# A decoder block on one core: the first group's projection goes first, the first batch gets its own table of places

## The chip, the cores and the metric

The kernel runs on one core of a Trainium2 chip. The metric is the device time of one execution in microseconds, the median of several runs.

## The reference

Eight batches of 512 tokens, width 512, 16 heads of 32:

```
x = x + Wo · attention(q = k = v = Wv · layernorm(x) + bv) + bo
x = x + attention(q = layernorm(x), k, v = halves of ctx, bias b, masked beyond a length)
x = x + W_down · (silu(W_gate · n) * (W_up · n)),  n = layernorm(x)
```

The feed-forward weights are integers divided by 127, with 1536 hidden channels. The mask adds -1e12 to the logits of keys at or beyond a batch's length. All is float32 in the reference.

## The kernel before, in words

Products that need more precision than one float16 are made of two: each operand has a high half (float16) and a low half (the float16 of what is left), and high x high, high x low and low x high are summed. ScalarE makes high halves (a cast with a scale) and VectorE low halves (scale, subtract).

Everything is written in one list of steps, made by `layout()` (L161 to L300). Every engine's program walks the list in order (`walk`, L542) and issues its own part of each step; semaphores join them. So the order of a step in the list is the order on each engine and on each DMA queue (SP's copies, and those that ScalarE issues). There are numbered slots: a batch has 64 slots of self-attention (one for each unit of 4 groups x 4 key tiles x 4 heads), 40 in the middle and 64 of cross-attention (`PHASE`, `MID`, `PERIOD`, L41 to L48). In a slot come, in this order, `maxima`, `probs`, steps after them, other steps, and feed-forward pieces. The tables of numbers at L49 to L80 say at which slot of a group each of its steps stands; all batches share them. The feed-forward of a batch runs in the slots of the next one, placed where `room` (L258 to L281) allows. Three PSUM banks (`work`) are handed out in list order (`Work`, L342).

A unit of attention is done twice. `maxima` (L724 on TensorE, L1077 on VectorE): scores of 128 queries against 512 keys into `score_a`, whose negative row maximum goes into `negmax`. They run 22 (self) or 30 (cross) units ahead. After a group's 16 units its maxima are transposed (L742), cast on ScalarE and copied by a DMA of ScalarE's queue (L917) as one more row into `q_stack`. `probs` (L748, L919): scores transposed with this row into `score_b`, exponentials on ScalarE into `probs`. `values` (L758) multiplies them with the values; GpSimd adds up four key tiles into `acc` (`sum_first`, `sum_third`, `sum_last`, L1189 to L1220), and `denom` (L780) sums over partitions.

In self-attention a group then goes `divide` (four reciprocals and a product, L1092), `fold` and `fold_lo`, `out_proj` (L807), `out_add`, `stats` and `rstd` (mean, variance, and on GpSimd the power -0.5), `scale`, `norm` (transposes), `norm_lo`. The copies `queries` (L655) put this into `q_stack` for cross-attention. The group is at the same time one of the four token tiles of the output.

`q_stack` and `k_stack` hold, for each group of four heads, three parts of 32 rows (high and low halves of q or k). They are filled from `pqT` by DMA, SBUF to SBUF: `fill_stack` (L574), three copies of 128 KB for each of q and k and each group.

The first batch. The list `first` (L283 to L295) has: statistics of x, the weights of the projection split into halves (ScalarE L861, VectorE L999, which waits for the six constants too, L1024), then for each token tile t scale, transposes, halves, and the projection `proj` (12 matmuls of 512 columns, L711), `proj_add` (bias, into `v_self`), `proj_t` (four transposes) and its halves into `pqT`. In between stands the splitting of Wo. Only after all four tiles come `stack_proj` for the four groups (SP L630, ScalarE L868) and `tables` (L1003, nine small VectorE steps for mask and bias rows). SP's first queue entries are x, four constant rows, the weights `wvT` (L598), then biases, positions and lengths (L599 to L604), then x again for the residual, Wo and the context's values.

`weights` and `to_half` (L251 to L253) load the 12 pieces of the feed-forward weights (768 KB each, SP) and convert them to float16 (ScalarE L992), at slots 3 + 7c and 9 + 7c of the first batch.

Of the kernel before, what the change touches and what calls it, by code (L numbers as in the profile page):

```python
# [8 lines left out]
F32 = mybir.dt.float32  # L9
# [6 lines left out]
P = 128  # L16
# [4 lines left out]
G = 4  # L21
# [27 lines left out]
LEAD = {SA: 22, CA: 30}  # L49
Q_LAST_TILE = (1, 2, 3)  # L50
LAG = 2
LATE = 3

DENOM = {SA: (24, 24, 24, 23), CA: (25, 23, 24, 24)}
DIVIDE = (24, 27, 25, 23)
DIVIDE_STEP = (1, 0, 0, 1)
FOLD = (29, 31, 27, 28)
OUT_AT = (32, 33, 30, 31)
OUT_ADD = (37, 37, 36, 33)
STATS2 = (39, 37, 37, 35)  # L60
SCALE2 = (41, 40, 39, 38)
NORM2 = (45, 42, 40, 40)
BACK = (29, 30, 28, 27)
EVAC = (17, 17, 17, 18)
SUM_FIRST = {SA: (10, 8, 8, 8), CA: (8, 8, 9, 7)}
THIRD = {SA: (12, 13, 11, 10), CA: (10, 12, 13, 12)}
SUM_LAST = {SA: (19, 16, 17, 15), CA: (16, 16, 15, 19)}

LOAD_X = 25
ADD_BO = (27, 30, 31, 35)  # L70
KEYS_AT = (7, 15, 25, 33)
STATS1 = (47, 50, 50, 51)
RSTD1 = 55
SCALE1 = (59, 61, 65, 66)

PROJ_AT = (13, 17, 21, 25)
NORM1 = (5, 7, 11, 14)
STATS3 = (79, 80, 81, 84)
SCALE3 = (83, 84, 86, 86)
NORM3 = (86, 86, 88, 88)  # L80
# [38 lines left out]
def max_slot(b, x, i):  # L119

    if x == SA:
        return sa_slot(b, i - LEAD[SA])
    return ca_slot(b, i - LEAD[CA] - (LATE if i < LEAD[CA] else 0))


def out_slot(g, k):


    return OUT_AT[g] + (k if g < 2 else k // 2)

# [30 lines left out]
def layout():  # L161
# [7 lines left out]
    for b in range(B):  # L169
        for x in (SA, CA):  # L170
            base = sa_slot(b, 0) if x == SA else ca_slot(b, 0)
            for i in range(PHASE):
                put(max_slot(b, x, i), UNIT_MAX, ("maxima", b, x, i))
                put(base + i, UNIT, ("probs", b, x, i))
            for g in range(G):
                at = max_slot(b, x, MAX_LAST[x][g]) + 1
# [5 lines left out]
                for kt in range(T):  # L182
                    put(at + HG * (kt | 1) + HG - 1 + LAG, AFTER, ("values", b, x, g, kt))
                put(at + EVAC[g], AFTER, ("evacuate", b, x, g))
                put(at + SUM_FIRST[x][g], OTHER, ("sum_first", b, x, g, 0), ("sum_first", b, x, g, 2))
                if SUMS[x][g] == "p":
                    for j in (0, 2):
                        put(at + THIRD[x][g] + j, OTHER, ("sum_third", b, x, g, j))
                put(at + SUM_LAST[x][g], OTHER, ("sum_last", b, x, g, 0), ("sum_last", b, x, g, 2))
                put(at + DENOM[x][g], AFTER, ("denom", b, x, g))  # L190
                if x == SA:
                    for q in range(T):
                        put(at + DIVIDE[g] + DIVIDE_STEP[g] * q, OTHER, ("divide", b, g, q))
                    put(at + FOLD[g], OTHER, ("fold", b, g))
                    put(at + FOLD[g] + 1, OTHER, ("fold_lo", b, g))
                    for k in range(KD):
                        put(at + out_slot(g, k), OTHER, ("out_proj", b, g, k))
                    put(at + OUT_ADD[g], OTHER, ("out_add", b, g))
                    put(at + STATS2[g], OTHER, ("stats", 2, b, g), ("rstd", 2, b, (g,)))
                    put(at + SCALE2[g], OTHER, ("scale", 2, b, g))  # L200
                    put(at + NORM2[g], OTHER, ("norm", 2, b, g))
                    put(at + NORM2[g] + 1, OTHER, ("norm_lo", 2, b, g))
                else:
                    put(at + DENOM[x][g] + 1, AFTER, ("den_copy", b, x, g))
# [1070 lines left out]
```

## Time and profile before

| | |
|---|---|
| median of 3 runs | 1755.95 us (1755.38 to 1758.74) |
| the profiled execution | 1754.26 us, span 1752.5 us |
| mean granted TensorE clock | 0.976 |
| PE busy | 1622.2 us (93%) |
| VectorE (DVE) busy | 1217.8 us (69%) |
| ScalarE (ACT) busy | 989.4 us (56%) |
| GpSimd (POOL) busy | 1150.0 us (66%) |

The profile shows one execution. Its rows name the line of the kernel, the engine, the operation, what it writes and from what. "Idle before" is the time in which an engine stood ahead of a group, with what released it. Times in the rows count from the span's first instruction. SPq and ACTq are the DMA instructions that SP and ScalarE issue; the transfers themselves run later on 16 shared DMA engines. The granted clock (PEclk) is TensorE's, 1.00 being 2.4 GHz and 0.50 being 1.2 GHz.

### The profile page before, as it was taken

The page shows a single profiled execution, that of the slowest core. Times are in us where ns is not written, and L with a number is a line of the kernel's source. Part 1 is how long each engine was busy: PE and PEld are TensorE (multiplying, and loading weights), DVE is VectorE, ACT ScalarE, POOL GpSimd, SP SyncE. Part 2 cuts the span into 40 slices and gives each one's busy share as a digit, 9 for nine tenths or more (in the row PEclk, how much of TensorE's full clock was granted, in tenths as well). Part 3 has the DMA queues.
Part 4 walks back from the last instruction along what each step waited for, and adds up shares of the span by engine and source line. Part 5 has one row for each costly group of instructions (what it writes and reads, how often), then busy time and mean ns, then how long its engine had stood idle before and what let it go on. Part 6 is the DMA issues. An engine that isn't in the chain of part 4 may idle for free.

```text
span 1752.5 us, 34367 instructions
## 1 busy us (share of the span) xinstructions
PE 1622.2 (93%) x13184; PEld 873.8 (50%) x13184; DVE 1217.8 (69%) x2203; ACT 989.4 (56%) x1903; POOL 1150.0 (66%) x809
## 2 busy tenths in 40 slices
PE   4876999999999999999999999999999999999899
PEld 2232335564465545654455644655456544554366
DVE  4766668785777668686687867776686857867242
ACT  2573667446663566636674566735676366745532
POOL 0491688647793598917896477935989178955931
PEclk9786999999999999999999999999999999999999
DMA  6643152103412044111421034110441123210000
GB/s 167 163 130 93 20 108 68 48 16 55 123 34 52 9 75 120 45 31 29 105 78 45 17 55 124 33 53 8 75 120 46 31 32 79 72 44 16 1 13 25
DMA packets 109397, 107.84 MB, mean 62 GB/s; under 512 B 38297, under 2 KB 87833, under 8 KB 108209
## 3 DMA queue, kind: packets, MB, share of 16 engines
q1 hardware_dynamic: 105458, 103.80, 24.0%
q10 hardware_dynamic: 3776, 1.84, 0.8%
q8 instruction: 105, 1.72, 0.4%
q14 instruction: 58, 0.48, 0.1%
HBM read 46.58 MB, written 8.41 MB: 31 GB/s over the span
## 4 chain that ended last, share of the span: by engine, by line
PE 71%; DVE 13%; issue 6%; POOL 4%; ACT 3%; DMA 2%; ACTq 0%; SPq 0%; POOLq 0%; DVEq 0%
PE work L833 17%; PE score_a L740 11%; PE score_b L756 9%; PE work L851 7%; PE attn L768 6%; DVE negmax L1084 6%; PE attn L774 5%; PE work L816 4%; PE work L711 4%; PE work L788 4%; DVE work L1099 2%; ACT probs L940 2%; PE work L699 2%; POOL acc L1212 1%; DVE actT L1060 1%
## 5 line engine op out<-in xcount | busy, mean ns | idle before, releaser
L1084 DVE TENSOR_REDUCE negmax<-score_a 128x1 f32<-128x512 f32 x1024 | 674.3, 683 | 272.0 <-PE score_a L740 267.2
L940 ACT ACTIVATE probs<-score_b 128x512 f32<-128x512 f32 x1024 | 585.2, 597 | 318.6 <-PE score_b L756 297.1
L740 PE MATMUL score_a<-k_stack,q_stack 99*128 99x512 f16 (+1 forms) x1024 | 396.7, 395 | 64.8 <-DVE negmax L1084 47.3
L756 PE MATMUL score_b<-q_stack,k_stack 100*128 100x512 f16 (+1 forms) x1024 | 391.6, 386 | 26.7 <-ACT probs L940 22.9
L1195 POOL TENSOR_TENSOR acc<-probs 128x1024 f32<-128x1024 f32 x128 | 299.9, 2365 | 127.1 <-PE work L788 104.9
L1235 POOL TENSOR_TENSOR hid<-hraw,hid 128x256 f16<-128x256 f32 x192 | 128.9, 672 | 207.1 <-ACT hid L986 207.1
L1219 POOL TENSOR_TENSOR acc<-acc,probs 128x1024 f32<-128x1024 f32 x112 | 263.0, 2361 | 0.0
L1212 POOL TENSOR_TENSOR acc<-acc,probs 128x1024 f32<-128x1024 f32 x112 | 261.6, 2359 | 0.0
L740 PEld LDWEIGHTS score_a<-k_stack,q_stack 99*128 99x128 f16 (+1 forms) x1024 | 99.9, 98 | 271.4 <-DVE negmax L1084 156.3
L833 PE MATMUL work<-x3T,wg 128*128 128x256 f16 x1536 | 200.2, 273 | 4.3 <-DVE actT L1060 4.3
L833 PE MATMUL work<-x3T,wu 128*128 128x256 f16 x1536 | 199.5, 273 | 0.0
L851 PE MATMUL work<-wd,hid 128*128 128x512 f16 x768 | 183.6, 379 | 0.0
L833 PEld LDWEIGHTS work<-x3T,wg 128*128 128x128 f16 x1536 | 148.5, 98 | 55.4 <-DVE actT L1060 10.5
L833 PEld LDWEIGHTS work<-x3T,wu 128*128 128x128 f16 x1536 | 149.4, 98 | 39.6 <-issue 2.1
L756 PEld LDWEIGHTS score_b<-q_stack,k_stack 100*128 100x128 f16 (+1 forms) x1024 | 99.8, 98 | 132.5 <-ACT probs L940 62.9
L1140 DVE SCALAR_TENSOR_TENSOR th<-th,work 128x256 f32<-128x256 f32 x192 | 79.8, 416 | 114.4 <-ACT th L981 114.4
L1173 POOL TENSOR_TENSOR rs<-mv,powers 128x1 f32<-128x1 f32 (+2 forms) x56 | 37.2, 664 | 149.1 <-DVE mv L1053 148.9
L774 PE MATMUL attn<-probs,v_self 128*32 128x128 f32 x4096 | 128.4, 278 | 0.0
L895 ACT ACTIVATE xn<-res,off,rs 128x512 f32<-128x512 f32 x64 | 67.6, 1070 | 103.8 <-POOL off L1181 103.8
L774 PEld LDWEIGHTS attn<-probs,v_self 128*32 128x32 f32 x4096 | 112.7, 138 | 24.6 <-issue 18.4
L768 PE MATMUL attn<-probs,v_ctx 128*32 128x512 f32 x1024 | 124.4, 604 | 0.0
L1099 DVE RECIPROCAL work<-work 128x128 f32<-128x128 f32 x128 | 115.5, 936 | 7.8 <-PE work L788 7.8
(82 smaller groups left out, 1713.1 us busy)
## 6 DMA issues: line engine op xcount, KB each, us to landing
k_stack<-pqT SPq DMA_DIRECT2D x192, 128.0 KB
q_stack<-pqT SPq DMA_DIRECT2D x84, 128.0 KB
xin<-in_x SPq DMA_DIRECT2D x32, 256.0 KB, 7.7
res<-in_x SPq DMA_DIRECT2D x8, 1024.0 KB, 5.3
v_ctx<-in_ctx SPq DMA_DIRECT2D x8, 1024.0 KB, 6.2
keyT<-in_ctx_kT SPq DMA_DIRECT2D x32, 256.0 KB, 3.1
out<-res SPq DMA_DIRECT2D x32, 256.0 KB, 2.3
q_stack<-actT SPq DMA_DIRECT2D x96, 64.0 KB
```

Of the source, the lines that this page charges most:

```text
L740: nc.tensor.matmul(score_a[:, n % 2, :], q_stack[0:K_MAX[x_], g, j, P * t:P * (t + 1)], k_stack[0:K_MAX[x_], g, j, :], start=True, stop=Tr ...
L756: nc.tensor.matmul(score_b[:, n % 2, :], k_stack[0:rows, g, j, P * kt:P * (kt + 1)], q_stack[0:rows, g, j, :], start=True, stop=True).then ...
L768: last = nc.tensor.matmul(attn[DH * j:DH * (j + 1), :], head_values(x_, kt, g, j), probs[:, kt, j, :], start=kt == 0, stop=kt == T - 1)
L774: last = nc.tensor.matmul(attn[DH * i:DH * (i + 1), P * j:P * (j + 1)], head_values(x_, kt, g, j), probs[:, kt, j, P * i:P * (i + 1)], sta ...
L833: last = nc.tensor.matmul(bank_of(key)[:, HALF * half:HALF * (half + 1)], wt[:, k, P * m:P * (m + 1)], x3T[:, a, k, HALF * hf:HALF * (hf + ...
L851: last = nc.tensor.matmul(bank_of(key), hid[:, a, m, P * tt:P * (tt + 1)], wd[:, m, :], start=m == 0 and a == 0, stop=m == MH - 1 and a == 1)
L940: nc.scalar.activation(probs[:, kt, j, :], score_b[:, n % 2, :], ACT.Exp, scale=(1.0 / (SP_ * SP_ * DH ** 0.5), 1.0 / CA_SCORE)[x_]).then_ ...
L1084: nc.vector.tensor_reduce(negmax[:, g % 2, T * j + t:T * j + t + 1], score_a[:, n % 2, :], AX_X, ALU.max, negate=True).then_inc(max_done, 1)
L1099: nc.vector.reciprocal(part, part).then_inc(inverted, 1)
L1195: nc.gpsimd.tensor_tensor(acc[:, j:j + 2], probs[:, 0, j:j + 2], probs[:, 1, j:j + 2], ALU.add).then_inc(sums, 1)
L1212: nc.gpsimd.tensor_tensor(acc[:, j:j + 2], acc[:, j:j + 2], probs[:, 3, j:j + 2], ALU.add).then_inc(sums, 1)
L1219: nc.gpsimd.tensor_tensor(acc[:, j:j + 2], acc[:, j:j + 2], probs[:, 2, j:j + 2], ALU.add).then_inc(third_added, 1)
```

## The change

Six things.

1. Group 0's 128 columns of the projection are computed first, for all four tiles: steps `lead` 0 to 3 (12 matmuls of 128 columns each, into one bank), `lead_add` (one VectorE pass), `lead_t` (four transposes), a cast, `lead_lo`, and `stack_proj` of group 0. The later `proj` of the first batch has only the other 384 columns. `tables` moves up to right behind the splitting of the projection's weights. The projections of tiles 2 and 3 move into the first slots (from slot -22, where the maxima of group 0 start), and groups 1 to 3 are stacked at slots -16 and -10. The VectorE half of splitting Wo gets its own step behind `stack_proj` of group 0.
2. The load of `wvT` goes from the fourth place of SP's queue to the first of ScalarE's.
3. The numbers become two tables, `FIRST` for batch 0 and `PLACES` for the other seven; most numbers of both differ from the old ones by one or two slots, some by three or four.
4. `to_half` gets its own list of slots, `weights` stands six slots ahead of it.
5. The mean and variance steps: a third column of `mv` holds the epsilon, and two `tensor_reduce` (a negated maximum of one element, a sum of two) write `moment`, where two `tensor_scalar` worked in place.
6. Before the reciprocal of `back_r`, VectorE waits for its own product of the group before.

The tables that differ (SA / CA where a table has both; FIRST where it differs from PLACES):

| name | before, all batches | PLACES | FIRST |
|---|---|---|---|
| LATE | 3 | 3 | 0 |
| DENOM SA | 24,24,24,23 | 24,24,24,22 | 24,23,24,22 |
| DENOM CA | 25,23,24,24 | 22,23,23,24 | 22,23,22,24 |
| DIVIDE; STEP | 24,27,25,23; 1,0,0,1 | 24,28,26,23; 1,0,0,1 | 24,25,25,24; 2,0,0,1 |
| FOLD | 29,31,27,28 | 30,32,26,28 | 30,32,27,28 |
| OUT_AT | 32,33,30,31 | 33,34,31,31 | 33,34,30,31 |
| OUT_ADD | 37,37,36,33 | 37,39,36,33 | 38,39,36,33 |
| STATS2 | 39,37,37,35 | 39,39,37,35 | 39,40,39,35 |
| SCALE2 | 41,40,39,38 | 41,41,38,38 | 41,42,42,38 |
| NORM2 | 45,42,40,40 | 45,42,41,40 | 47,43,45,40 |
| BACK | 29,30,28,27 | 29,30,28,28 | 27,30,26,27 |
| EVAC | 17,17,17,18 | 17,18,20,19 | 17,17,22,18 |
| THIRD SA | 12,13,11,10 | 15,14,12,10 | 13,14,11,11 |
| KEYS_AT | 7,15,25,33 | 7,15,25,31 | 7,15,25,33 |
| STATS1; RSTD1 | 47,50,50,51; 55 | 47,52,53,53; 53 | 46,49,50,50; 54 |
| SCALE1 | 59,61,65,66 | 60,62,65,65 | 60,61,64,66 |
| PROJ_AT | 13,17,21,25 | 13,17,21,25 | 13,17,21,29 |
| NORM1 | 5,7,11,14 | 4,5,10,14 | 4,6,11,15 |

LOAD_X, ADD_BO, SUM_FIRST, CA's THIRD, SUM_LAST, STATS3, SCALE3 and NORM3 move by up to three slots too.

```diff
-LEVELS = (240, 310, 285, 300, 210, 290, 275, 225, 220)
+LEVELS = (235, 310, 285, 300, 210, 295, 275, 225, 220)
+TO_HALF = (9, 19, 34, 50, 63, 69, 76, 82, 88, 93, 105, 113)
-HOLD, HOLD_AT = 19, -4
+HOLD, HOLD_AT = 20, -4
...
+    at = min(slots)
+    for t in (2, 3):
+        for k in range(KD):
+            put(at + k // 2, OTHER, ("proj", 0, t, k))
+        put(at + 2, OTHER, ("proj_add", 0, t), ("proj_t", 0, t - 1), ("proj_lo", 0, t - 1))
+        at += 3
+    put(at, OTHER, ("proj_t", 0, T - 1), ("proj_lo", 0, T - 1))
+    put(at, OTHER, ("stack_proj", 0, 1))
+    put(at + 6, OTHER, ("stack_proj", 0, 2), ("stack_proj", 0, 3))
...
-    first += [("weight_v",), ("scale", 1, 0, 0), ("scale", 1, 0, 1), ("norm", 1, 0, 0), ("scale", 1, 0, 2),
+    first += [("weight_v",), ("tables",), ("scale", 1, 0, 0), ("scale", 1, 0, 1), ("norm", 1, 0, 0), ("scale", 1, 0, 2),
+              ("norm", 1, 0, 1), ("norm_lo", 1, 0, 0), ("scale", 1, 0, 3), ("lead", 0), ("norm", 1, 0, 2),
+              ("norm_lo", 1, 0, 1), ("lead", 1), ("norm", 1, 0, 3), ("norm_lo", 1, 0, 2), ("norm_lo", 1, 0, 3),
+              ("lead", 2), ("lead", 3), ("weight_o",), ("lead_add",), ("lead_t",), ("lead_lo",), ("stack_proj", 0, 0),
+              ("weight_o_lo",)]
+    for t in (0, 1):
         first += [("proj", 0, t, k) for k in range(KD)] + [("proj_add", 0, t)]
+    first += [("proj_t", 0, 0), ("proj_lo", 0, 0)]
...
-                    wait_released(sp, ("proj_t", b, T - 1))
+                    wait_released(sp, ("lead_t",) if (b, g) == (0, 0) else ("proj_t", b, T - 1))
...
+                    for k in range(KD):
+                        for n, (a, c) in enumerate(((0, 0), (0, 1), (1, 0))):
+                            last = nc.tensor.matmul(bank_of(("lead",))[:, P * t:P * (t + 1)],
+                                                    actT[:, a, k, P * t:P * (t + 1)], wv[:, c, k, 0:P],
+                                                    start=k == 0 and n == 0, stop=k == KD - 1 and n == 2)
...
+            act.dma_start(wv_raw, wvT.rearrange("(k p) e -> p k e", p=P)).then_inc(wraw_in[0], 16)
             weight_hi(0, wv_raw, wv)
...
-                    nc.vector.tensor_scalar(mean, mean, -1.0, None, ALU.mult).then_inc(moments[ln], 1)
-                    nc.vector.tensor_scalar(var, var, EPS, None, ALU.add).then_inc(moments[ln], 1)
+                    nc.vector.tensor_reduce(moment[:, ln - 1, lo:hi, 0:1], mv[:, ln - 1, lo:hi, 0:1], AX_X, ALU.max,
+                                            negate=True).then_inc(moments[ln], 1)
+                    nc.vector.tensor_reduce(moment[:, ln - 1, lo:hi, 1:2], mv[:, ln - 1, lo:hi, 1:3], AX_X,
+                                            ALU.add).then_inc(moments[ln], 1)
...
+                    if b or g:
+                        wait_released(dve, ("back_o", *divmod(G * b + g - 1, G)))
                     nc.vector.reciprocal(rcol[:], work[:, bank, :].rearrange("p (n i) -> p n i", i=DH)[:, :, 0]
```

## Rows read from the trace of the kernel before

**Rows 1.** Busy time by stretch: us, then busy (x instructions) by engine, PEclk, DMA share, GB/s

```profile
0.00:60.00 60.00, 33.93 (x112) 12.79 (x113) 34.98 (x59) 14.53 (x19) 2.07 (x11) 0.80 0.73 162
...
470.00:680.00 210.00, 201.03 (x1673) 110.63 (x1670) 156.96 (x285) 126.14 (x247) 148.80 (x104) 1.00 0.25 60
```

**Rows 2.** Timeline of PE, 14 to 60 us: start, us, line, operation [idle before]

```profile
15.96 1.11 PE L699 MATMUL work<-ident,xin 128*128 128x128 f32 x4 [0.53 <-ACT xin L895]
...
20.32 0.60 PE L699 MATMUL work<-ident,xin 128*128 128x128 f32 x4
21.27 2.76 PE L711 MATMUL work<-wv,actT 128*128 128x512 f16 x12 [0.35 <-DVE v_self L1067]
...
40.64 1.04 PE L740 MATMUL score_a<-k_stack,q_stack 96*128 96x512 f16 x2 [8.84 <-DMA q_stack<-pqT]
...
56.80 0.61 PE L756 MATMUL score_b<-q_stack,k_stack 97*128 97x512 f16 x1
```

**Rows 3.** Timeline of SP's DMA issues, 0 to 50 us

```profile
33.18 8.12 SPq L577 DMA_DIRECT2D k_stack<-pqT  x12
```

**Rows 4.** Busy time by microsecond, columns as in rows 1

```profile
34.00:35.00 1.00, 0.00 (x0) 0.00 (x0) 0.97 (x3) 0.00 (x0) 0.00 (x0) 1.00 0.47 157
35.00:36.00 1.00, 0.00 (x0) 0.00 (x0) 0.97 (x3) 0.00 (x0) 0.00 (x0) 0.84 1.17 169
...
55.00:56.00 1.00, 0.81 (x2) 0.10 (x1) 1.00 (x2) 0.00 (x0) 0.00 (x0) 0.50 0.06 11
...
62.00:63.00 1.00, 1.00 (x4) 0.32 (x3) 0.70 (x2) 0.74 (x2) 0.00 (x0) 0.51 1.10 238
```

**Rows 5.** The chain of waits, 0 to 80 us: start, us, what

```profile
53.18 3.56 DMA q_stack<-shift_row
```

**Rows 6.** Timeline of VectorE (DVE), 0 to 60 us

```profile
7.79 2.47 DVE L1043 BATCH_NORM_STATS2 bst<-xin 128x6 f32<-128x512 f32 x4 [7.79 <-DMA xin<-in_x]
...
13.39 2.29 DVE L999 SCALAR_TENSOR_TENSOR wv<-probs,wv 128x2048 f16<-128x2048 f32 x1 [2.44 <-DMA lens_i<-in_lens]
15.60 0.68 DVE L1060 SCALAR_TENSOR_TENSOR actT<-work,actT 128x512 f16<-128x512 f32 x1
...
33.08 0.13 DVE L1006 CAST probs<-probs 8x1 f32<-8x1 int32 x1
...
36.07 0.17 DVE L1020 TENSOR_SCALAR gate<-gate 128x8 f32<-128x8 f32 x1
...
44.68 7.65 DVE L1084 TENSOR_REDUCE negmax<-score_a 128x1 f32<-128x512 f32 x11
```

**Rows 7.** Timeline of GpSimd (POOL), 60 to 260 us

```profile
120.42 0.56 POOL L1173 TENSOR_TENSOR rs<-mv,powers 128x1 f32<-128x1 f32 x1 [2.97 <-DVE mv L1053]
...
131.97 4.71 POOL L1212 TENSOR_TENSOR acc<-acc,probs 128x1024 f32<-128x1024 f32 x2
...
156.67 0.55 POOL L1173 TENSOR_TENSOR rs<-mv,powers 128x1 f32<-128x1 f32 x1 [18.49 <-DVE mv L1053]
```

**Rows 8.** Timelines of PE, ScalarE (ACT) and VectorE, 128 to 180 us

```profile
166.07 1.03 PE L740 MATMUL score_a<-k_stack,q_stack 99*128 99x512 f16 x2 [1.34 <-DMA q_stack<-actT]
...
144.49 1.48 ACT L992 ACTIVATE wd<-hid 128x1536 f16<-128x1536 int32 x1 [3.48 <-DMA hid<-in_wdT]
145.88 0.58 ACT L969 ACTIVATE actT<-work 128x512 f16<-128x512 f32 x1
...
144.24 0.69 DVE L1103 TENSOR_TENSOR work<-attn_raw,work 128x512 f32<-128x512 f32 x1
```

**Rows 9.** Timeline of ScalarE, 0 to 20 us

```profile
10.73 1.91 ACT L861 ACTIVATE wv<-probs 128x2048 f16<-128x2048 f32 x1 [8.72 <-DMA probs<-in_wvT]
...
15.11 0.80 ACT L895 ACTIVATE xin<-xin,off,rs 128x512 f32<-128x512 f32 x1
```

**Rows 10.** The chain of waits, 470 to 680 us, longest pieces

```profile
570.48 3.50 PE work L833 x32
```

**Rows 11.** Who waited for whom, PE, 470 to 1520 us: total, times, longest

```profile
PE score_a L740 <- DVE negmax L1084: 23.8, 38, 1.4
```

More of the change, by code:

```diff
@@ L67 @@
[L67 to L80, printed above, removed]
+PLACES = {
+    "LEAD": {SA: 22, CA: 30},
+    "LATE": 3,
+    "LAG": 2,
+    "DENOM": {SA: (24, 24, 24, 22), CA: (22, 23, 23, 24)},
+    "DIVIDE": (24, 28, 26, 23),
+    "DIVIDE_STEP": (1, 0, 0, 1),
+    "FOLD": (30, 32, 26, 28),
+    "OUT_AT": (33, 34, 31, 31),
+    "OUT_ADD": (37, 39, 36, 33),
+    "STATS2": (39, 39, 37, 35),
+    "SCALE2": (41, 41, 38, 38),
+    "NORM2": (45, 42, 41, 40),
+    "BACK": (29, 30, 28, 28),
+    "EVAC": (17, 18, 20, 19),
+    "SUM_FIRST": {SA: (10, 8, 8, 8), CA: (8, 9, 9, 7)},
+    "THIRD": {SA: (15, 14, 12, 10), CA: (10, 12, 13, 11)},
+    "SUM_LAST": {SA: (19, 16, 17, 15), CA: (16, 16, 15, 19)},
+    "LOAD_X": 24,
+    "ADD_BO": (26, 30, 31, 35),
+    "KEYS_AT": (7, 15, 25, 31),
+    "STATS1": (47, 52, 53, 53),
+    "RSTD1": 53,
+    "SCALE1": (60, 62, 65, 65),
+    "PROJ_AT": (13, 17, 21, 25),
+    "NORM1": (4, 5, 10, 14),
+    "STATS3": (80, 80, 82, 84),
+    "SCALE3": (82, 84, 86, 86),
+    "NORM3": (86, 86, 88, 88),
+}
@@ new lines @@
+FIRST = dict(PLACES, **{
+    "LATE": 0,
+    "DENOM": {SA: (24, 23, 24, 22), CA: (22, 23, 22, 24)},
+    "DIVIDE": (24, 25, 25, 24),
+    "DIVIDE_STEP": (2, 0, 0, 1),
+    "FOLD": (30, 32, 27, 28),
+    "OUT_AT": (33, 34, 30, 31),
+    "OUT_ADD": (38, 39, 36, 33),
+    "STATS2": (39, 40, 39, 35),
+    "SCALE2": (41, 42, 42, 38),
+    "NORM2": (47, 43, 45, 40),
+    "BACK": (27, 30, 26, 27),
+    "EVAC": (17, 17, 22, 18),
+    "SUM_FIRST": {SA: (10, 8, 8, 9), CA: (8, 9, 9, 7)},
+    "THIRD": {SA: (13, 14, 11, 11), CA: (10, 12, 12, 11)},
+    "SUM_LAST": {SA: (19, 16, 17, 15), CA: (16, 18, 15, 19)},
+    "LOAD_X": 23,
+    "ADD_BO": (27, 30, 31, 34),
+    "KEYS_AT": (7, 15, 25, 33),
+    "STATS1": (46, 49, 50, 50),
+    "RSTD1": 54,
+    "SCALE1": (60, 61, 64, 66),
+    "PROJ_AT": (13, 17, 21, 29),
+    "NORM1": (4, 6, 11, 15),
+    "STATS3": (80, 80, 82, 85),
+    "NORM3": (85, 86, 88, 88),
+})
@@ L169, in layout @@
     for b in range(B):
+        p = PLACES if b else FIRST
         for x in (SA, CA):
@@ L321, in release_of @@
         return ("denom", step[1], SA, step[2])
-    ends = {"proj_add": "proj", "proj_lo": "proj_t", "shift_row": "shift", "back_r": "back_d", "back_add": "back_o",
+    ends = {"lead_add": "lead", "lead_lo": "lead_t", "proj_add": "proj", "proj_lo": "proj_t", "shift_row": "shift", "back_r": "back_d", "back_add": "back_o",
             "out_add": "out_proj", "silu": "gate_up", "den_copy": "denom", "down_add": "down"}
@@ L556, in normalized, with own_groups @@
             return xin[:, t, :] if ln == 1 else xn[:, t % 2, :]
+        def own_groups(b):
+            return range(1 if b == 0 else 0, G)
         THIRDS = {"d": HG, "p": HG // 2, "n": 0}
@@ L719, in do @@
                     bank = bank_of(step)
[L720 removed]
+                    for g in own_groups(b):
                         last = nc.tensor.transpose(bank[:, P * g:P * (g + 1)], v_self[:, t, P * g:P * (g + 1)],
```

191 lines of the change are left out of this document (101 added, 90 removed).

## The prediction

> **What bounds the kernel now.** I read the long windows first [rows 1]. In the steady stretch (470 to 1520 us) TensorE is busy for some 201 to 202 us of every 210, so a batch there is bound by its matmuls. The first 60 us are different (PE busy 33.9): no feed-forward work exists yet in the first batch to fill TensorE. What happens there is decided by latencies, and every microsecond that they grow or shrink passes on to the end, because all later batches queue behind.
>
> Then the start, engine by engine. TensorE ends its last transposes of the projection at 31.8 us and stands for 8.84 us until the first score_a at 40.64, released by a copy into q_stack [rows 2]. SP starts to issue its twelve copies into k_stack at 33.2 us, 0.7 us each [rows 3], and ScalarE the same number into q_stack beside it. Six of them are group 0's: from issue to first matmul 7.4 us. The transfer engines are full from 34.5 to 55.0 us [rows 4], so 24 copies take 20.5 us, 0.855 us each. The row of maxima of group 0, which every exponential of that group needs, is issued on ScalarE's queue at 53.18, behind these copies, and takes 3.56 us [rows 5]; the first score_b follows at 56.80 [rows 2]. So two things set the first score_b at the same time: the maxima (sixteen at 0.695 us [rows 6]) and the end of all the copies.
>
> After that, GpSimd leads through the first self-attention: sums of 4.7 us one behind the other, with few gaps, one of 2.97 us for a mean and variance [rows 7]. Then it stands 18.49 us while the last group's chain goes denominator, division, fold, output projection, statistics [rows 7, 8].
>
> **The start.** I follow the new order instruction by instruction, with durations of before.
>
> The weights of the projection are now loaded from ScalarE's queue at once. In before x lands at 7.79 and the weights at 10.73 [rows 6, 9]. Sharing the engines, x may land as late as 10.73. But the chain runs through VectorE: its low half of the weights starts at 13.39, held by the last small constant, and takes 2.29 [rows 6]. I keep 13.4, as the bytes ahead of that constant are the same: 15.7. Now the tables stand right behind it: 33.08 to 36.24 in before, where they were free (VectorE had nothing else) [rows 6]; here 3.2 us go on the path: 18.9. Even with x at 10.73, the way from its landing to the first scale (7.79 to 12.64, 4.85 us), scale 0.8, transposes 1.1 and cast 0.6 [rows 2, 8, 9] end by 18.1, so x stays hidden.
>
> Low half of tile 0 (0.69): 19.6. A lead tile has 12 matmuls of 128 columns. The trace has none of these; by columns of the projection (12 of 512 in 2.76 us [rows 2]) it is 0.69 us, by count at the 256-column rate (32 in 3.50 us [rows 10]) 1.31. I take 1.2. Lead 0 ends 20.8, transposes of tile 2 (0.60) 21.4, cast (0.60) and low half (0.69) 22.7; lead 1 in the meantime 22.6, transposes of tile 3 23.2, cast and low half 24.6; lead 2 by 24.4, lead 3 25.8. One bias addition 26.5, four transposes 27.1, cast 27.7, low half 28.4. Group 0's copies are thus issued at 28.4 instead of 33.2, and with 7.4 us the first maximum comes at 35.8 instead of 40.64: 4.8 us gained.
>
> But the rest of the projection is behind it. In the new order the matmuls of tiles 2 and 3 stand in the first slots, and in each slot the maximum comes first. TensorE runs in order, so it has tiles 0 and 1 done by some 32 us, stands until 35.8, and only then computes tiles 2 and 3. Groups 1 to 3 wait for all four tiles. From 35.8: seven maxima of 0.695 (4.9), five VectorE steps of 0.69 for additions and low halves (3.5), and about 1.2 us in which VectorE waits for a transposition and a cast: 9.6 us. The 18 remaining copies are issued at 45.4. With the 1.3 us from issue to first packet and 0.855 us each they end at 62.1; the row of maxima is behind them and lands 1.7 us after the end, as before (55.0 to 56.7): first score_b at about 64.0, against 56.8. **Plus 7.2 us.** It is a wait that takes the place of the one removed: 24 copies at 33.2 became 6 early and 18 late. The maxima don't set it: the 17th maximum waits for group 1's copy (52.8), the transposition of the row is at 53.2, ten before the copies end. Bounds: lead tiles by columns and faster hand-offs give 2.6 us off, plus 4.6; TensorE at half clock in the projections is below (plus 12.6). Nothing absorbs it: POOL's sums start on the exponentials.
>
> **The first batch's own table.** *Self-attention.* GpSimd's sums are the same. Group 1's division starts 2 slots earlier, its output addition and statistics 2 to 3 later; the 2.97 us gap hangs on them. It could vanish or double: minus 3 to plus 3. Five conversions of weights (1.48 us each on ScalarE [rows 8]) fall before slot 64 instead of eight. I take minus 0.9. *The middle.* LATE goes from 3 to 0, so the maxima of cross-attention start three slots later, and up to three fewer of them (0.6 to 0.69 each) sit on VectorE between the denominator's reciprocals and the low half of the last tile [rows 8]: minus 2.0. They must be made up afterwards, where TensorE stands 1.34 us for a copy of queries anyway: plus 0.7. The fold of group 3 had its input at 144.93 and started at 145.88, behind a conversion that had waited for its transfer until 144.49 [rows 8]; conversions are now at slots 69 and 76, the one at 76 behind the fold: minus 1.0. Sum minus 2.3, bounds minus 6 (twice the idle pieces named here) and plus 3 (a conversion or its 768 KB load colliding with the queries' copy). Two more conversions land in cross-attention, where ScalarE has idle time beside TensorE: nothing; without that cover, 3 us.
>
> **Seven batches with the shared table.** TensorE's waits on maxima there are 23.8 us in five batches [rows 11], 4.8 per batch, all of it at VectorE's order. Most of the last group's chain keeps its slots; the evacuations of groups 1 to 3 go 1 to 3 slots later, so ScalarE stands less in front of an unfinished product. A shift of a slot or two can give or take a part of the 4.8 us: minus 8 to plus 8 over seven batches. I take minus 0.2 per batch, **minus 1.5**.
>
> **The small steps.** The two tensor_scalar on mean and variance touch one to four elements, like the smallest of the tables' steps (0.13 to 0.17 [rows 6]); as reductions of one or two elements they cost between 0.1 and 0.3, in seven chains a batch of which only the first batch's last is on a path of latencies: nothing, at most plus 1. The wait that VectorE gets before the reciprocal of back_r is for its own multiplication of one group before, done some 20 us earlier: nothing queued behind it loses time; if the group's steps ran close together, a few tenths per group.
>
> **Sum.** 7.2 - 0.9 - 2.3 - 1.5 = plus 2.5. The profiled execution took 1754.3 us, 1752.5 of them span; it becomes 1756.8. The median of the runs is 1.7 above it: 1755.95 + 2.5 = 1758.5.
>
> **Rivals.**
> *A, the clock.* In before TensorE stood from 31.8 and its granted clock went to 0.5 (1.2 GHz) between 35 and 36 us, and came back only between 62 and 63 [rows 4]. Now it stands from 32 to 35.8 and then has 24 matmuls of 384 columns and 12 transposes to do. At 2.4 GHz the matmuls are 2.76 / 12 x 0.75 = 0.17 us each, at half 0.35: 4.2 us more, with the transposes 5.4. Plus 7.9 in all, 1763.9. For it: nearly the same idle time; against it: the stretch is 5 us shorter. The Trainium skill (TensorE: Matmul & The Clock Gate, Part 1) says the engine is throttled by default and activity releases it; by that rule the idle stretch would bring this rival's time, or part of it.
> *B, faster: the shared table pays.* If its changed places remove a quarter of the waits on maxima (4.8 us a batch), it is 8.4 us in seven batches instead of 1.5: 1755.95 + 7.2 - 3.2 - 8.4 = 1751.5. It decides from 4.0 us on (0.6 per batch). For it: the waits are real and all at one line; against: the chain with the largest of them is hardly moved.
> *C, faster: the copies don't queue.* If the last 18 copies ran faster than 0.855 us, or the row of maxima passed them, the first score_b would be set by the maxima alone, 35.8 + 16 x 0.695 + 3.5 + 1.2 and some 4 for the shift, about 55.6: minus 1.2; with the other terms 1750.1. Against it: 3.56 us in before, right where the copies end.
> *D, the reduction forms are slow, or the bank order of the whole schedule shifts badly:* 1761.
>
> **How the numbers follow.** Main case 0.42 (its own range 1754 to 1763), A 0.20, B 0.22, C 0.09, D 0.07. Beyond 0.2% (3.5 us, about what a measurement of this kernel tells from no change): slower = A, most of D, a third of the main case: 0.38. Faster = B, C and a little of the main case, 0.31, as B and C are not sure to pass 3.5. Same: 0.31. The main case is nearest to no measurable change with a lean to slower. Range 1748 to 1766.
>
> **What would show it.** In the changed profile: first score_a near 35.8; the last copies of groups 1 to 3 issued near 45 and the transfer engines full until about 62; the first score_b near 64, released by the copy of the row of maxima; the granted clock between 36 and 46; GpSimd's gap before the last rs of self-attention below 18.5; TensorE's waits on negmax from 4.8 per batch to 4.6. The prediction is wrong if the first score_b comes before 58, or if TensorE's idle time in the steady stretch changes by more than 1 us a batch.

## The result, and the profile after

The changed kernel takes 1750.38 us in the median (1747.22 to 1754.85), the kernel before 1756.12 beside it on the same chip: ratio 0.9963, 95% interval 0.9949 to 0.9977. It is 5.7 us faster, where 2.5 slower was forecast; the time is inside the range, the sign is not the main case's. The profiled execution took 1751.94 us, 1750.1 of them span, at a mean granted clock of 0.971.

The steady stretch first. Busy time by stretch of the kernel after, columns as in [rows 1]:

```profile
0.00:60.00 60.00, 31.37 (x151) 17.37 (x151) 31.92 (x56) 13.02 (x17) 3.23 (x12) 0.86 0.62 143
...
35.00:36.00 1.00, 0.00 (x0) 0.00 (x0) 0.00 (x0) 0.00 (x0) 0.00 (x0) 1.00 0.69 87
36.00:37.00 1.00, 0.00 (x0) 0.00 (x0) 0.00 (x0) 0.00 (x0) 0.00 (x0) 0.53 0.00 0
...
42.00:43.00 1.00, 1.00 (x5) 0.73 (x4) 0.63 (x2) 0.00 (x0) 0.00 (x0) 0.55 0.00 0
43.00:44.00 1.00, 1.00 (x7) 0.59 (x6) 0.99 (x3) 0.49 (x1) 0.00 (x0) 1.00 0.00 0
...
470.00:680.00 210.00, 204.43 (x1747) 112.97 (x1750) 155.28 (x285) 125.88 (x249) 150.81 (x105) 1.00 0.26 62
```

TensorE is busy for 204.43 of 210 us where it was 201.03. That is the gain, and it recurs in every batch. The first row shows the reverse: it has done less by 60 us (31.37 against 33.93 in [rows 1]).

Who waited for whom on PE, 470 to 1520 us, in the kernel after:

```profile
PE score_a L808 <- DVE negmax L1174: 16.0, 26, 1.1
PE score_b L824 <- ACT probs L1014: 4.4, 11, 0.4
```

Against [rows 11] the waits on maxima fell from 23.8 us in 38 times to 16.0 in 26.

The start, on the timeline of PE after:

```profile
20.18 1.44 PE L760 MATMUL work<-wv,actT 128*128 128x128 f16 x12 [0.84 <-DVE actT L1137]
...
32.54 0.52 PE L789 MATMUL work<-ident,v_self 128*128 128x128 f32 x3 [0.27 <-DVE v_self L1145]
37.03 0.61 PE L808 MATMUL score_a<-k_stack,q_stack 96*128 96x512 f16 x1 [3.97 <-DMA q_stack<-pqT]
37.43 2.13 PE L779 MATMUL work<-wv,actT 128*128 128x384 f16 x6
39.35 0.63 PE L808 MATMUL score_a<-k_stack,q_stack 96*128 96x512 f16 x1
39.77 2.13 PE L779 MATMUL work<-wv,actT 128*128 128x384 f16 x6
...
43.05 1.14 PE L779 MATMUL work<-wv,actT 128*128 128x384 f16 x6
...
56.06 0.61 PE L808 MATMUL score_a<-k_stack,q_stack 96*128 96x512 f16 x1 [2.24 <-DMA q_stack<-pqT]
...
67.81 0.61 PE L824 MATMUL score_b<-q_stack,k_stack 97*128 97x512 f16 x1 [6.97 <-DMA q_stack<-shift_row]
...
187.07 0.61 PE L824 MATMUL score_b<-q_stack,k_stack 100*128 100x512 f16 x1 [4.87 <-DMA q_stack<-shift_row]
```

Six matmuls of a projection stand between two maxima, 2.13 us each time at first and 1.14 from 43 us on. The first score_b comes at 67.81, 11.0 us after that of before ([rows 2]).

The timeline of ScalarE after has the issues of the copies into q_stack and of the two rows of maxima:

```profile
29.76 2.23 ACTq L627 DMA_DIRECT2D q_stack<-pqT  x3
...
48.60 6.37 ACTq L627 DMA_DIRECT2D q_stack<-pqT  x9
...
57.21 0.61 ACTq L991 DMA_DIRECT2D q_stack<-shift_row  x1
...
181.59 0.51 ACTq L991 DMA_DIRECT2D q_stack<-shift_row  x1
```

And the chain of waits after has the transfers that the path runs through (start, us from issue to landing):

```profile
50.11 5.90 DMA q_stack<-pqT
...
57.21 10.55 DMA q_stack<-shift_row
...
144.93 8.47 DMA hid<-in_wuT
...
181.59 5.44 DMA q_stack<-shift_row
```

In before the first row took 3.56 us ([rows 5]); here it waits 10.55 us behind 18 copies issued 15 us later than those of before.

To see where the 5.7 us come from I compared the time of the first exponential of each half batch between profiled executions (SA is self-attention, CA cross-attention; changed kernel or variant minus before, us; the variants are those of the experiments):

```
              b0 SA   b0 CA   b1 CA   b4 CA   b7 CA   per batch, b1 CA to b7 CA
after         +11.0   +15.0   +12.1    +4.4    -2.3   -2.4
small steps    +1.1    +0.7    -3.1    -8.0   -12.6   -1.6
shared table   -0.2    +1.9    -1.7    -9.3   -17.0   -2.5
old shared    +10.5   +12.5   +10.7    +6.0    +2.1   -1.4
undo reduce    +9.8   +12.2   +11.9    +8.1    +5.1   -1.1
```

The changed kernel is 15 us behind when cross-attention of the first batch begins, and then wins 2.4 us in each batch. I had given the batches 0.2 each. The table compares single executions: these two end 2.3 us apart (1751.94 and 1754.26), the medians 5.7.

### The profile page after: what moved, and what is told of

Same layout as the page of the kernel before. It is cut to its first block, busy times and chain, and to the rows that moved or that the text cites. A ratio compares the mean times of both kernels' runs of the same rounds, so it can differ in the third digit from the quotient of the medians.

```text
span 1750.1 us, 34502 instructions
## 1 busy us (share of the span) xinstructions
PE 1625.7 (93%) x13232; PEld 879.1 (50%) x13232; DVE 1207.2 (69%) x2205; ACT 984.6 (56%) x1904; POOL 1151.2 (66%) x810
## 3 DMA queue, kind: packets, MB, share of 16 engines
q8 instruction: 106, 1.74, 0.4%
## 4 chain that ended last, share of the span: by engine, by line
PE 75%; DVE 11%; issue 4%; ACT 3%; DMA 3%; POOL 1%; SPq 1%; ACTq 1%; DVEq 0%; POOLq 0%
PE work L901 17%; PE score_a L808 11%; PE score_b L824 10%; PE work L919 7%; PE attn L842 6%; PE attn L836 6%; DVE negmax L1174 5%; PE work L884 5%; PE work L779 5%; PE work L856 4%; DVE work L1189 3%; ACT probs L1014 2%; PE work L748 2%; DMA q_stack<-shift_row 2%; DVE actT L1137 1%
## 5 line engine op out<-in xcount | busy, mean ns | idle before, releaser
L1313 POOL TENSOR_TENSOR acc<-acc,probs 128x1024 f32<-128x1024 f32 x112 | 263.2, 2364 | 12.1 <-ACT probs L1014 12.1
L1267 POOL TENSOR_TENSOR rs<-moment,powers 128x1 f32<-128x1 f32 (+2 forms) x56 | 37.5, 669 | 144.7 <-DVE moment L1129 144.7
```

Of the source, the lines that this page charges most:

```text
L1313: nc.gpsimd.tensor_tensor(acc[:, j:j + 2], acc[:, j:j + 2], probs[:, 2, j:j + 2], ALU.add).then_inc(third_added, 1)
```

## The experiments

All variants are made from the changed kernel. Where "start of before" stands, its list `first` and the load order of the weights are those of before. "Old table" is the single table of before. Medians are in us, the ratios against before on the same chip.

**The parts taken apart.** Four variants ran together (before beside them 1755.16).

*Small steps alone.* Everything as in before but the two reductions and the wait for `back_o`.

```diff
-                    nc.vector.tensor_scalar(mean, mean, -1.0, None, ALU.mult).then_inc(moments[ln], 1)
-                    nc.vector.tensor_scalar(var, var, EPS, None, ALU.add).then_inc(moments[ln], 1)
+                    nc.vector.tensor_reduce(moment[..., 0:1], mv[..., 0:1], AX_X, ALU.max, negate=True)...
+                    nc.vector.tensor_reduce(moment[..., 1:2], mv[..., 1:3], AX_X, ALU.add)...
```

> Before with only the new mean and variance steps (two tensor_reduce, a third column) and the wait before back_r; all tables, levels and slots old. Theory: no change, 1754 to 1758 us. Rival (the steps are part of the gain of 2.5 us a batch): 1750 or less; rival on the other side: over 1760.

Measured: 1743.06, ratio 0.9934 (0.9919 to 0.9950): 12.1 us faster. By the ratio it is 11.6. This part I had priced at nothing, and alone it brings more than the whole change.

*Shared table for the seven later batches,* on the start of before, first batch with the old table and old weight slots, small steps as changed.

```diff
+USE_FIRST = OLD
+USE_REST = PLACES
...
-        p = PLACES if b else FIRST
+        p = USE_REST if b else USE_FIRST
```

> The start of before (all four groups stacked at once), the old numbers for batch 0 and the old slots for the weights; the seven later batches take the new shared table and the new feed-forward levels; mean and variance steps and the wait before back_r as in the changed kernel. Theory (the shared table gives some 2.5 us a batch, because in the changed trace the lag behind before falls from 17.3 us at batch 1 to -2.3 at the last cross-attention): 1736 to 1739 us. Rival (the lag is made up by slack in later batches whatever the table, so the new table gives nothing by itself): 1754 to 1757 us.

Measured: 1738.28, 0.9908 (0.9889 to 0.9926). The number lies where I expected it, the theory behind it doesn't hold: I had put all of the 2.5 us a batch on the shared table, and 1.6 of them come with the small steps alone.

*Start of before with both new tables.*

```diff
-    first += [("weight_v",), ("tables",), ... ("lead", 0), ...
+    first += [...the list of before...]
```

> The changed kernel with the start of before (no lead steps, all groups stacked after the whole projection, weights loaded from SP's queue); both new tables and the new slots of the weights' conversions stay. Theory (start costs 11 us): 1738 to 1741 us, and first exponential near 57.4 us. If batch 0's own table is what loses the further 6 us, cross-attention of batch 0 starts still 2 to 5 us late against before (near 176 to 178); if these 6 us follow from the late start, it starts at 173 or earlier and the time is 1732 to 1736 us. Rival (the new start is not slower once the rest is in place): 1750 us.

Measured: 1740.05, 0.9917 (0.9902 to 0.9932). The new start alone therefore costs 10.3 us (1750.4 against 1740.05; 8.1 by the ratios against before, as the two ran at different times). Cross-attention of the first batch began 1.3 us after that of before. That lies between my two cases for the further 6 us, 2 to 5 late if the first batch's table loses them and no delay if they follow from the late start, and decides for neither.

*The changed kernel with the old table for the seven batches.*

```diff
+USE_FIRST = FIRST
+USE_REST = OLD
...
-HOLD, HOLD_AT = 20, -4
+HOLD, HOLD_AT = 19, -4
...
-        p = PLACES if b else FIRST
+        p = USE_REST if b else USE_FIRST
```

> The changed kernel, with the old numbers and the old feed-forward levels for the seven later batches. Theory: the 11 us lost before the first score_b and the 6 us more lost in batch 0 stay to the end: 1770 to 1775 us. Rival (slack makes it up): 1750 to 1754 us.

Measured: 1757.32, 1.0012 (1.0002 to 1.0022). My number missed by 13 us because it was made without the small steps; against the changed kernel it gives 6.9 us for the shared table (8.6 by the ratios).

So the parts, from one kernel to the next, are: small steps minus 12.1, shared table minus 4.8 (1738.3 against 1743.1; the two intervals overlap, but the table above agrees: 2.5 a batch against 1.6, and 2.4 against 1.4), the first batch's table and weight slots plus 1.8 (1740.05 against 1738.28, less than the measurement can tell), new start plus 10.3. They add up to minus 4.8 because each starts where the one before ended; the 0.9 that is missing to minus 5.7 is the difference between two medians of before. Taken out of the changed kernel instead, the shared table is worth 6.9 to 8.6 and the small steps, below, 6.4 to 7.7: the parts are not the same in every surrounding. The first batch's own table gives nothing in all, though it moves much: its self-attention is shorter, its cross-attention begins behind a slower transfer (the middle, below).

**Why small steps bring 12 us.** Their line's summary in the trace of before and of the variant. Columns: count, then duration in ns, min/median/max. Before:

```profile
L1052 DVE TENSOR_SCALAR mv<-mv x56: 153/155/1815, 10.7 to 1681.4; 128x1 f32<-128x1 f32 x32, 128x2 f32<-128x2 f32 x16, 128x4 f32<-128x4 f32 x8
```

Small steps alone:

```profile
L1157 DVE TENSOR_REDUCE moment<-mv x56: 153/154/158, 10.7 to 1668.8; 128x1 f32<-128x1 f32 x32, 128x2 f32<-128x2 f32 x16, 128x4 f32<-128x4 f32 x8
```

Median and minimum are equal. The maximum is not: 13 of the 56 tensor_scalar took 0.47 to 1.8 us, and no reduction took over 158 ns. The 13 all have two elements a partition. The same line of before, by form (busy us, mean ns):

```profile
L1052 DVE TENSOR_SCALAR mv<-mv 128x2 f32<-128x2 f32 x16 | 15.4, 963 | 0.5
L1052 DVE TENSOR_SCALAR mv<-mv 128x1 f32<-128x1 f32 x32 | 4.9, 154 | 1.1
```

One of the long ones, on the timeline of VectorE before:

```profile
672.03 0.47 DVE L1052 TENSOR_SCALAR mv<-mv 128x2 f32<-128x2 f32 x1
...
676.66 1.72 DVE L1052 TENSOR_SCALAR mv<-mv 128x2 f32<-128x2 f32 x1
678.29 0.16 DVE L1053 TENSOR_SCALAR mv<-mv 128x2 f32<-128x2 f32 x1
678.36 0.68 DVE L1084 TENSOR_REDUCE negmax<-score_a 128x1 f32<-128x512 f32 x1
```

on that of GpSimd before:

```profile
672.65 0.71 POOL L1173 TENSOR_TENSOR rs<-mv,powers 128x2 f32<-128x2 f32 x1 [0.17 <-DVE mv L1053]
...
673.67 4.67 POOL L1209 TENSOR_TENSOR probs<-probs 128x1024 f32<-128x1024 f32 x2
```

and on that of PE before:

```profile
679.09 0.39 PE L740 MATMUL score_a<-k_stack,q_stack 96*128 96x512 f16 x1 [0.84 <-DVE negmax L1084]
```

GpSimd's sum runs from 673.67 to 678.34. The tensor_scalar starts at 676.66 and ends at 678.38, with the sum. The maximum queued behind it is late, and TensorE, which bounds the stretch, waits 0.84 us for it. The other twelve are alike: each ends within 0.03 us of the end of a GpSimd instruction that was running when it started. In the variant the same place reads, on VectorE

```profile
672.05 0.15 DVE L1157 TENSOR_REDUCE moment<-mv 128x2 f32<-128x2 f32 x1
```

and on GpSimd

```profile
669.06 4.69 POOL L1333 TENSOR_TENSOR probs<-probs 128x1024 f32<-128x1024 f32 x2 [0.26 <-PE attn L873]
```

Here too the sum is running (to 673.75), and the step takes 0.15. The Trainium skill (SBUF — State Buffer, Who interferes with whom) says that tensor_scalar can take the port pair that VectorE shares with GpSimd, as a lock for the whole instruction, and that tensor_reduce never does on trn2. The trace agrees with both halves for two and for four elements a partition. With one element no tensor_scalar waited, though GpSimd was at work: in the variant "undo reduce" below, on VectorE and on GpSimd,

```profile
547.03 0.15 DVE L1128 TENSOR_SCALAR mv<-mv 128x1 f32<-128x1 f32 x1
...
543.70 4.70 POOL L1305 TENSOR_TENSOR acc<-acc,probs 128x1024 f32<-128x1024 f32 x2
```

and all 32 of that form average 154 ns in both kernels. So in before only the steps that take two tiles at once had anything to gain.

That could still be the order of slots and not the instruction, or the new wait. Two variants ask (before beside them 1757.44).

*One of the two steps as tensor_scalar again,* out of place, the other a reduction:

```diff
-                    nc.vector.tensor_reduce(moment[..., 1:2], mv[..., 1:3], AX_X, ALU.add)...
+                    nc.vector.tensor_scalar(moment[..., 1], mv[..., 1], EPS, None, ALU.add)...
```

> The kernel of small steps, all tables and the start old, with one edit: the negated mean stays a tensor_reduce, but the variance plus epsilon is again a tensor_scalar (out of place now, into moment). Theory (a tensor_scalar between SBUF operands cannot start while a GpSimd operation runs, a tensor_reduce can; in the trace of before L1052 took up to 1.81 us and ended with GpSimd's sum): now this second instruction takes 1.7 us where the first did, and the time goes back to 1753 to 1757 us. Rival (the first instruction behind bn_aggr pays, whatever it is, or working in place is what costs): 1741 to 1745 us.

Measured: 1754.18, 0.9989 (0.9976 to 1.0001): nearly the whole gain gone; by the first exponentials its rate is minus 0.1 a batch. Its two lines, x56 each:

```profile
L1157 DVE TENSOR_REDUCE moment<-mv 128x1 f32<-128x1 f32 (+2 forms) x56 | 8.7, 155 | 1.9
...
L1159 DVE TENSOR_SCALAR moment<-mv 128x1 f32<-128x1 f32 (+2 forms) x56 | 20.3, 363 | 0.0
```

The stall moved to the step that is a tensor_scalar (20.3 us in all, mean 363 ns), and the reduction just ahead of it stayed at 155. Working in place is not what costs.

*The wait for `back_o` alone,* with the old steps:

```diff
+                    if b or g:
+                        wait_released(dve, ("back_o", *divmod(G * b + g - 1, G)))
```

> The kernel of small steps with the two tensor_scalar in place as in before: of the small steps only the wait before back_r is left. All tables, levels and the start old. Theory (the mean and variance steps are the whole 12 us): 1754 to 1757 us. Rival (the wait before back_r orders VectorE better and gives part of it): 1745 to 1752 us.

Measured: 1756.59, 0.9999 (0.9989 to 1.0009). The wait is worth nothing, as forecast.

*Within the changed kernel:* only the two steps put back (before beside it 1755.12).

```diff
-                    nc.vector.tensor_reduce(moment[..., 0:1], ...
-                    nc.vector.tensor_reduce(moment[..., 1:2], ...
+                    nc.vector.tensor_scalar(mean, mean, -1.0, None, ALU.mult)...
+                    nc.vector.tensor_scalar(var, var, EPS, None, ALU.add)...
```

> The changed kernel with one part undone: mean and variance steps are again the two tensor_scalar in place. Theory (the reductions are worth 12 us in any surrounding): 1761 to 1764 us, with L-mean steps of up to 1.8 us beside GpSimd's sums. Rival (the new tables put these steps away from GpSimd's sums, so the gain of 12 us is not there a second time): 1750 to 1754 us.

Measured: 1756.79, 1.0007 (0.9995 to 1.0019). Between the two theories: the steps are worth 6.4 to 7.7 us here (medians, ratios), not 12. On its timeline the long ones stand at other places, for example in the third batch:

```profile
484.05 1.29 DVE L1128 TENSOR_SCALAR mv<-mv 128x2 f32<-128x2 f32 x1
...
526.71 2.39 DVE L1129 TENSOR_SCALAR mv<-mv 128x4 f32<-128x4 f32 x1
```

GpSimd's sums end at 485.31 and 529.07, with them. The two lines are busy for 21.7 and 24.1 us, some 29 us of stall where before has 13, yet the rate a batch changes by 1.3 (2.4 against 1.1) where it was 1.6, and TensorE's waits on maxima (470 to 1520 us) by 5.9 us (21.9 against 16.0) where they changed by 8.4 (23.8 against 15.4). So the length of the stalls alone doesn't give their cost; that it depends on how soon TensorE needs the maximum behind them is my reading, not tested. Seven times 1.3 is more than the 6.4 between the medians, but the two profiled executions do differ by 8.6: that of the variant took 1760.58, near the slowest of its ten and 3.8 above their median. What made it longer isn't known.

**The start.** Its 11 us come from two causes: the late projection (18 copies issued at 48.60 instead of forecast 45.4), and the row of maxima behind them. First the queue alone: copies of groups 2 and 3 go behind the row.

*On the start of before* (with the shared table):

```diff
-    first += [("stack_proj", 0, g) for g in range(G)] + [("tables",)]
+    first += [("stack_proj", 0, g) for g in (0, 1)] + [("tables",)]
+    put(-4, OTHER, ("stack_proj", 0, 2), ("stack_proj", 0, 3))
...
+                    if b == 0 and g >= 2:
+                        sp.wait_ge(shift_t, 1)
```

> The kernel with the new shared table, old start and old table for batch 0 (1738.3 us), with one edit: the copies of groups 2 and 3 into the stacks are issued only behind the copy of group 0's row of maxima. Theory (that row waits in ScalarE's queue behind the stacks' copies): it lands 1.7 instead of 3.6 us after its issue, first exponential at 55.4 to 55.8 instead of 57.2, total 1736 to 1737 us. Rival (the copies are not what it waits for): 57.2 and 1738 us. Against both: groups 2 and 3 come late for their maxima, over 1739.

Measured: 1742.77, 0.9919 (0.9903 to 0.9935), no better than without (1738.28), and over both forecasts, as the third case named there. The first exponential came at 57.35 instead of 57.20: without the queue the maxima set it, at the same time. What was lost came after it: the second group's row took 4.80 us instead of 3.32, and the last exponential of the first self-attention is 5.9 us behind before instead of 2.4.

*On the new start:*

```diff
-    put(at + 6, OTHER, ("stack_proj", 0, 2), ("stack_proj", 0, 3))
+    put(-4, OTHER, ("stack_proj", 0, 2), ("stack_proj", 0, 3))
...
+                    if b == 0 and g >= 2:
+                        sp.wait_ge(shift_t, 1)
```

> The changed kernel with one edit: the copies of groups 2 and 3 are issued only behind the copy of group 0's row of maxima. Theory (10.55 us from issue to landing of that row are the 12 copies ahead of it): it lands 1.7 to 4 us after its issue at 57.2, first exponential at 60 to 62 instead of 68.45, total 1742 to 1744 us. Rival (the late start of group 1's copies alone sets it, or the remaining projection on TensorE does): 66 or later and 1748 to 1751 us.

Measured: 1747.26, 0.9945 (0.9930 to 0.9960). The first exponential came at 60.02 instead of 68.45, as expected; the time fell by 3.1 only. Its chain of waits shows what took the place:

```profile
58.98 10.44 DMA hid<-in_wgT
...
72.07 5.72 DMA q_stack<-shift_row
```

The second group's row now queues behind the postponed copies, and ahead of it ScalarE stands 1.2 us for a weight load that SP issues behind them. Holding two groups passes the delay to the next row.

*Projection complete before the first maxima.* Tiles 2 and 3 go into the list `first`; first batch with the old table (before beside it and the next two 1755.12).

```diff
-    at = min(slots)
-    for t in (2, 3):
-        ...
+    for t in (2, 3):
+        first += [("proj", 0, t, k) for k in range(KD)] + [("proj_add", 0, t), ("proj_t", 0, t - 1), ("proj_lo", 0, t - 1)]
```

> New start, but the projections of tiles 2 and 3 stand in the list before the first maxima instead of in their slots, and groups 1 to 3 are stacked right after; old table for batch 0, new shared table, small steps (the comparison is the kernel with the old start and these tables, 1738.3 us, first exponential 57.2). Theory (the new start loses because those projections wait behind the first maxima, and all late copies behind them): the copies of groups 1 to 3 are issued near 40 instead of 48.6 us, end near 56.5, first exponential 57.5 to 59, total 1738 to 1740 us. Rival (the loss is in splitting the copies, six early and 18 later, or in the later x): first exponential over 63, total over 1744.

Measured: 1741.11, 0.9921 (0.9906 to 0.9935). The late copies are issued at 39.62 instead of 48.60 and the first score_b comes at 59.16 instead of 67.81. Nearly all of the 9 us of the order are found, but TensorE still waits 4.49 us on the row, and the time lies a microsecond above the range I had given. The start, the only difference to the variant "shared table", still costs 2.8 us (2.3 by the ratios).

*The same, and group 3's copies alone behind the row:*

```diff
-    put(at + 6, OTHER, ("stack_proj", 0, 2), ("stack_proj", 0, 3))
+    put(min(slots), OTHER, ("stack_proj", 0, 2))
+    put(-4, OTHER, ("stack_proj", 0, 3))
...
+                    if b == 0 and g == 3:
+                        sp.wait_ge(shift_t, 1)
```

> The same, with the copies of group 3 alone held behind group 0's row of maxima. Theory (with the copies off its path, the first score_b follows 22 maxima at 0.7 us after 37 us): the row lands near 53, first exponential 54 to 55, and as only six copies run beside it the second row isn't late: total 1735 to 1736.5 us. Rival (as with two groups held, the second row is late by more than is won): 1738 or more.

Measured: 1738.42, 0.9904 (0.9890 to 0.9919). That is the number of the rival. First exponential at 56.52, some 2 us later than expected; the first stacks were issued at 31.06 here, 29.69 in the run before, and 0.6 of these 1.4 us are x, which landed at 11.40 for 10.82. The second row was late as well, as the rival had it: 4.18 us for 3.14. Which of the two weighs more isn't shown.

*The same, with the weights back in the fourth place of SP's queue and the tables behind the low half of tile 1:*

```diff
-            act.dma_start(wv_raw, wvT.rearrange("(k p) e -> p k e", p=P)).then_inc(wraw_in[0], 16)
+            sp.dma_start(wv_raw, wvT.rearrange("(k p) e -> p k e", p=P)).then_inc(wraw_in[0], 16)
...
-    first += [("weight_v",), ("tables",), ("scale", 1, 0, 0), ...
+    first += [("weight_v",), ("scale", 1, 0, 0), ... ("norm_lo", 1, 0, 1), ("tables",), ("lead", 1), ...
```

> The same as the one before, with the projection's weights again in the fourth place of SP's queue and the tables' nine VectorE steps behind the low half of tile 1. Theory (weights on ScalarE's queue delay x by 2.9 us, and the tables stand on the path with 3.2 us): x lands at 7.8 to 8 instead of 10.7, first maxima at 33 to 34.5 instead of 37, first exponential 51 to 52.5, total 1732 to 1734 us. Rival (the constant that the low half of the weights waits for, at 13.4 to 14.1, sets it either way, and VectorE's later steps take the gain back): first maxima over 36, total 1735 or more.

Measured: 1732.82 (1730.98 to 1733.27), 0.9870 (0.9853 to 0.9886). It beats both kernels, before by 22.3 us and the changed one by 16 to 18 (by the ratios and by the medians). Its timeline of ScalarE has the issues

```profile
26.41 2.21 ACTq L658 DMA_DIRECT2D q_stack<-pqT  x3
...
36.35 4.16 ACTq L658 DMA_DIRECT2D q_stack<-pqT  x6
...
47.73 0.60 ACTq L1024 DMA_DIRECT2D q_stack<-shift_row  x1
```

and that of PE the first score_b:

```profile
51.17 0.61 PE L858 MATMUL score_b<-q_stack,k_stack 97*128 97x512 f16 x1
```

Against the changed kernel, group 0 is issued 3.35 us sooner, groups 1 and 2 12.25 sooner, and the first score_b comes 16.6 us sooner, with no wait on the row: score_a fills the time, one maximum behind the other. Against "shared table", which has the same tables and the start of before, it is 5.5 us faster (6.7 by the ratios), and its first exponential comes 5.4 us sooner; holding copies back on the start of before had brought that exponential no sooner. So moving the first columns ahead can pay; what spoilt it was what stood around it. How the last 5.6 us, from the run before to this one, divide between the weights' queue and the tables' place wasn't tried.

## Why the prediction was wrong, step by step

- **The small steps: the failing step.** "Nothing, at most plus 1" was minus 12.1 alone. I priced two tensor_scalar by the table steps of [rows 6], 0.13 to 0.17. Those run at 33 us, when GpSimd has nothing to do. The line itself has a median of 155 ns and a mean of 387 (21.7 us for 56 in the view of lines), and neither the mean nor the maximum did I read. 56 times 0.155 is 8.7, so 13 us of stall stood in the trace of before, on VectorE, in front of maxima for which TensorE waits 4.8 us a batch [rows 11]. I even attributed those waits to "VectorE's order" without asking what was in front of the maxima.
- **The seven batches, right in sign and mis-sized.** Minus 0.2 a batch was 0.9 to 1.1 (minus 4.8 to minus 6.9 in all by the medians, where I had minus 1.5). Rival B put a quarter of the waits, 8.4 us; it is a little nearer, but its reason isn't what happened: waits on maxima stayed at 16.0 with the new table, as with the small steps alone (15.4). Another wait went, PE's on ScalarE's scaling, 3.8 us in five batches in before and with the small steps alone, and no longer in its list with the shared table:

```profile
PE score_a L839 <- DVE negmax L1204: 15.4, 26, 1.4
...
PE work L777 <- ACT xn L994: 3.8, 5, 0.8
```

  (who waited for whom, PE, 470 to 1520 us, small steps alone). 3.8 in five batches is 0.8 a batch of the 0.9 to 1.1.
- **The start, right in mechanism, 7.2 became 11.0.** By terms: group 0 was issued at 29.76 (forecast 28.4) and the first score_a came at 37.03 (35.8), 1.2 late; the low half of tile 0 was done at 20.03 for 19.6, the first lead tile took 1.44 us for 1.2. x landed at 10.71, the latest I had allowed, and stayed hidden. From the first score_a to the late copies it took 11.6 us for 9.6. That is rival A in part: the granted clock went to 0.53 in the microsecond before the first score_a and was back at 43 (windows above), and the two blocks of six matmuls between the first three maxima took 1.92 us each on the chain, the two after 43 us 0.98: 1.9 us more. The rule of the Trainium skill that I quoted there (TensorE: Matmul & The Clock Gate, Part 1) was borne out for this stretch, not for all of the remaining projection. From the issue to the first score_b 19.2 for 18.6. Together 1.2, 2.0 and 0.6: the 3.8 that were missing.
- **Rival C** (the copies don't queue) fell: the row took 10.55 us. The variant that held two groups shows it: 60.02 instead of 68.45.
- **First batch's self-attention:** lag 11.0 at the first exponential, 9.2 at the last: minus 1.8 for forecast minus 0.9.
- **The middle, wrong in sign.** Minus 2.3 was plus 5.7 (lag 9.2 to 15.0). 3.7 of it is one transfer: cross-attention's row of maxima took 5.44 us, where it took 1.74 in before. SP's issues after, right in front of it:

```profile
172.40 7.66 SPq L627 DMA_DIRECT2D q_stack<-actT  x12
180.11 1.12 SPq L724 DMA_DIRECT2D hid<-in_wdT  x2
```

  Two loads of 768 KB, for weights that the new slots convert here, are issued 1.5 us before the row at 181.59. In the four variants with the new first-batch table and slots the row took 5.42 to 5.66 us, in the eight with the old ones 1.7 to 3.3. I had named a 768 KB load that collides, at 3 us and at the edge of the range, and aimed it at the queries' copy. The other 2 us differ between executions: GpSimd's gap of 18.49 us [rows 7] was 19.52 after, where a load (144.93 for 8.47 us) held ScalarE's conversion in front of the last group's scaling, but 17.4 and 16.8 in the two variants with the same first batch. So the gain that I had seen in this gap is there at times, and the row takes it back. Moving these loads alone wasn't tried, so the collision is read from the traces and not tested.
- **Sum.** Forecast minus 0.9, minus 2.3, minus 1.5, plus 7.2. Start and middle came out 4 and 8 us worse than worked out, the table 3 to 5 and the small steps 6 to 12 better. With the small steps put back the changed kernel stands at 1.0007 of before, with the old table at 1.0012: without either of them it isn't faster. The steps, worth 12.1 alone and as much as the table in the changed kernel, are the term that I had put at nothing. That the time fell inside my range is luck: errors of some 12 us one way and 10 to 18 the other cancelled. The test that I had written, idle of TensorE changing by over 1 us a batch, is what failed: 3.4 us in the 210 of the first window.

## What to carry to other kernels

For every instruction that a change touches, read the longest duration and the mean beside the median; where they differ, lay its end beside what the other engines end. On VectorE write tiny fix-ups of two or more elements a partition beside a busy GpSimd as reductions. When a piece of work is split so that its first part goes early, find what the second part's transfers will stand in front of: a small transfer on the critical path wants the large ones behind it, though not so many that the next small one waits for them, and with the second part brought forward too the split cost 2.8 us instead of 10.3.

## What the runs showed of the hardware

- A tensor_scalar of two elements a partition lasted 1.72 us where GpSimd was summing 128x1024 tiles, one of four elements 2.39, each to the end of GpSimd's instruction. One of a single element took 0.15 in the middle of such a sum. Reductions of two and four elements took at most 0.158 in the same places.
- 4 KB of maxima took 1.7 us from issue to landing when the transfer engines were nearly free, 5.4 behind two loads of 768 KB on the other queue and 10.55 behind eighteen copies of 128 KB.
- One megabyte at the head of the second queue moved the landing of x from 7.79 ([rows 6]) to 10.71; back in fourth place of the first queue, x landed at 7.75.
